# Ten picked columns of 56 in place of eight in the gathers of three graph layers

## The diff under test

The number of picked columns in a chunk goes from 8 to 10, and that of the gathered ones from 48 to 46. One temporary of the index preparation, which for 10 columns no longer fits beside another in a line of 512 words, moves to the start of another buffer.

```diff
-PICKS = 8
+PICKS = 10
 POOLED = JC - PICKS
...
                 s = lines[0][:, 0:NQ]
-                whole_part = lines[1][:, NQ:2 * NQ].bitcast(I32)
+                whole_part = dst_rows[:, 0:NQ].bitcast(I32)
                 link(ts(whole_part, s, 1.0 / LOW, None, ALU.mult))
```

## The program it belongs to

```python
def _L1_gnn_ref(h, attn_w, src, dst):          # attention
    e = (h @ attn_w[:d])[src] + (h @ attn_w[d:])[dst]
    e = jnp.where(e >= 0, e, LEAKY_SLOPE * e)
    m = jax.ops.segment_max(e, dst, num_segments=N)
    ex = jnp.exp(e - m[dst])
    alpha = ex / jax.ops.segment_sum(ex, dst, num_segments=N)[dst]
    return jax.ops.segment_sum(h[src] * alpha[:, None], dst, num_segments=N)

def gcn_conv(x, W, b, row, col, n_nodes):      # called twice, relu after each
    xw = x @ W
    norm = dinv[row] * dinv[col]
    return jax.ops.segment_sum(norm[:, None] * xw[row], col, num_segments=n_nodes) + b
```

## The kernel as it stood

| what | value |
|---|---|
| time, median of 3 runs | 11796.68 us (11781.13 to 11800.73) |
| profiled execution, its own time | 11808.45 us |
| its span | 11806.6 us |
| TensorE busy | 7106.5 us (60%) |
| VectorE busy | 6746.2 us (57%) |
| ScalarE busy | 3396.5 us (29%) |
| GpSimd busy | 8419.4 us (71%) |
| mean granted TensorE clock | 0.795 |
| chain that ended last | POOL 52%, issue 22%, DVE 14%, PE 5%, ACT 5% |

### Profiler output for the unedited kernel

One profiled execution on the slowest core, in us unless ns is written; L12 is line 12 of the kernel. 1 busy time (PEld: TensorE's weight loads), 2 busy tenths in 40 slices (PEclk: granted clock), 3 DMA queues, 4 the chain that ended last, 5 costly groups with the idle time before them and its releaser, 6 DMA issues.

```text
span 11806.6 us, 125772 instructions
## 1 busy us (share of the span) xinstructions
PE 7106.5 (60%) x37048; PEld 3946.3 (33%) x37048; DVE 6746.2 (57%) x11923; ACT 3396.5 (29%) x11008; POOL 8419.4 (71%) x8378
## 2 busy tenths in 40 slices
PE   2289999436666603666666666654666655666661
PEld 2155555213333301333333333332333323333331
DVE  9623332235555534999999999974444442444442
ACT  0033343100000003777777777760000001000000
POOL 6777777577777767767676767647777775777776
PEclk9976665568888856999999999987888875888886
DMA  3144554111111111111111111101111111111111
GB/s 124 16 60 65 65 67 53 29 22 31 31 31 31 31 35 23 27 27 27 27 24 31 24 30 24 30 15 30 29 29 29 29 29 24 29 29 29 29 29 27
DMA packets 914587, 405.38 MB, mean 34 GB/s; under 512 B 755049, under 2 KB 884982, under 8 KB 913901
## 3 DMA queue, kind: packets, MB, share of 16 engines
q1 hardware_dynamic: 658730, 269.24, 10.5%
q0 software_dynamic: 255424, 131.17, 7.9%
HBM read 229.87 MB, written 169.99 MB: 34 GB/s over the span
## 4 chain that ended last, share of the span: by engine, by line
POOL 52%; issue 22%; DVE 14%; PE 5%; ACT 5%; DMA 1%; DVEq 1%; ACTq 0%; POOLq 0%; SPq 0%
POOL zin L482 32%; POOL ea L482 6%; ACT prod L744 4%; POOL fetched L482 4%; DVE prod L1486 3%; DVE fetched L1496 3%; PE psum L944 3%; DVE att L1496 3%; POOL spread L487 2%; POOL dst_rows L482 2%; POOL att L482 2%; POOL qtemp L482 2%; DVE zout L1158 2%; DVE zin L1183 1%; PE psum L949 1%
## 5 line engine op out<-in xcount | busy, mean ns | idle before, releaser
L482 POOL DMA_INDIRECT zin<-table,idx x5600 | 5471.0, 977 | 1746.5 <-issue 1634.5
L887 PE MATMUL psum<-zin,dst_rows 128*128 128x448 bf16 (+1 forms) x14112 | 3011.8, 371 | 1905.4 <-DVE dst_rows L1278 1902.2
L887 PEld LDWEIGHTS psum<-zin,dst_rows 128*128 128x128 bf16 x14112 | 1400.5, 101 | 3313.1 <-DVE dst_rows L1278 1943.4
L944 PE MATMUL psum<-wz,tz 128*128 128x400 bf16 x6272 | 1483.4, 364 | 1140.6 <-DVE prod L1486 1138.8
L638 ACT ACTIVATE dst_rows<-ident,rest 128x128 f32<-128x128 f32 x675 | 270.3, 401 | 4128.3 <-PE psum L878 4128.2
L744 ACT ACTIVATE prod<-psum,hid 128x48 f32<-128x48 f32 x6272 | 1257.1, 390 | 99.7 <-PE psum L949 77.0
L1486 DVE TENSOR_TENSOR prod<-psum,hid 128x768 f32<-128x768 f32 x1176 | 1081.5, 947 | 238.5 <-ACT hid L754 201.3
L944 PEld LDWEIGHTS psum<-wz,tz 128*128 128x128 bf16 x6272 | 598.2, 105 | 1758.2 <-DVE prod L1486 1268.0
L1317 DVE TENSOR_TENSOR_SCAN zout<-psum,carry,zin 128x56 f32<-128x56 f32 (+1 forms) x1792 | 425.2, 311 | 1265.5 <-DMA zin<-table,idx 1265.5
L605 ACT ACTIVATE tz<-psum 128x512 bf16<-128x512 bf16 (+4 forms) x1205 | 854.5, 754 | 766.9 <-PE psum L853 408.4
L482 POOL DMA_INDIRECT ea<-table,src_idx x728 | 689.0, 946 | 221.8 <-issue 221.8
(11 more groups left out here) (268 smaller groups left out, 7623.5 us busy)
## 6 DMA issues: line engine op xcount, KB each, us to landing
rows<-zout SPq DMA_DIRECT2D x112, 896.0 KB, 3.9
zin<-table,idx POOLq DMA_INDIRECT x5600
rows<-zout SPq DMA_DIRECT2D x28, 952.0 KB, 3.9
spread<-ea SPq DMA_DIRECT2D x33, 784.0 KB
zin<-in_a SPq DMA_DIRECT2D x28, 896.0 KB
zin<-spread SPq DMA_DIRECT2D x28, 896.0 KB
dst_rows<-spread SPq DMA_DIRECT2D x28, 896.0 KB
ea<-table,src_idx POOLq DMA_INDIRECT x728
```

Source lines behind the costliest of these rows:

```text
L482: return pool.indirect_dma_start(out=dst, out_offset=None, in_=src, in_offset=bass.IndirectOffsetOnAxis(ap=index, axis=0))
L887: ins = pe.matmul(picked_p[odd][:, 0:n], hot_rows[odd][:, way, :], thirds(k)[third][:, way, :], start=(way == 0 and third == 0), stop=(way ...
L944: ins = pe.matmul(y[:, place[j], 1, 0:NB], rows_[1 + r], wz[q][:, NA + r * NB:NA + (r + 1) * NB], start=(r == 0 and q == 0), stop=(r == 1 ...
```

## Expected

The prediction took GpSimd's gathers to bound attention and both convolutions, with the added picks fitting into waits on other engines. From 11796.7 us it took off 209 us, giving 11588 us, 8 times in 10 between 11572 and 11618 us.

## Timing with the edit

The edit saved 1.7% of the run time.

| | before | with the change |
|---|---|---|
| time, median of 4 runs | 11798.70 us (11781.13 to 11803.67) | 11588.21 us (11586.58 to 11592.04) |
| ratio to before | 1 | 0.9825, 95% interval 0.9808 to 0.9842 |
| profiled execution's span | 11806.6 us | 11587.8 us |

The kernel became 210.5 us faster by the medians, 1.75% by the ratio; the ratio's interval stands for some 186 to 227 us. The page of the kernel after begins with the busy time of each engine, and in its fourth part gives the chain that ended last, as shares of the span.

The account below looks back on a forecast made before the run.

Parts of the forecast that it names:

- GpSimd sets the pace in these layers: In attention and both convolutions, GpSimd's gathers of 1.245 us each fill the stretches; a chunk of 48 takes 59.75 us.
- The size of the saving: On GpSimd's path, two gathers fewer save 2.49 us a chunk, over 84 chunks in three layers 209 us.
- the added picks fit into VectorE's waits: Two picks, 8.9 us in attention; a chunk's slack falls from 23.03 to about 12 us (convolution), 19.33 to 8 (attention).
- The longer list of picked indices: 25% longer, made on VectorE three times at most; with the moved temporary a few us, mostly hidden behind gathers.
- The tail: At the end of each layer, the scans of the last chunk stay as they were.
- The way to a slower kernel that was named: TensorE staying at its slow first-pick speed: chunk 74 us, kernel about 12990 us; held unlikely, slower given 0.02.

## Looking back

### Why the prediction was right, and what in it was off

In the three changed layers the work goes in 28 chunks of 56 columns each. A column is either gathered, by one indirect DMA that GpSimd issues, or picked from a table in SBUF by matmuls on TensorE and work on VectorE.

The main cause: in these three layers a chunk lasts as long as GpSimd needs to issue its gathers, 1.25 us each, and the change takes two of them out of each of 84 chunks. With two gathers of each chunk left out, their columns holding old contents, and nothing else changed, the kernel took 11577.55 us (0.9811 of before); with the two picks added and the gathers kept, it took 11794.39 us (0.9997). The change itself took 11588.21 us (0.9825).

- That GpSimd sets the pace in these layers: right. It issues 241 gathers in 300 us before and after, with 0.30 us of issue between two of them, and in attention and both convolutions the stretch from the first gather to the last scans became 69.9, 70.4 and 70.2 us shorter.
- The size of the saving, forecast as 209 us from 1.245 us for a gather, measured as 210.5 us in the three stretches: slightly under. The 1.245 was worked out as 300 us divided by 241, a count that takes in gathers cut by the ends of the stretch. From start to start they are 1.25 us apart, and 168 of them are 210.0 us.
- That the forecast of 11588 us and the median of 11588.21 us agree to a fraction of a us is luck: the forecast started from a median of three runs, 11796.7 us, where four runs gave 11798.7, and these 2 us too little made up for a saving taken 1.5 us too small.
- That the added picks fit into VectorE's waits, which were to fall to about 12 us in a convolution and 8 us in attention: right. In the same stretches waits of 11.88 and 8.23 us were measured after, from 23.03 and 19.33.
- The longer list of picked indices was expected three times at most, at a few us in all. It is made twice, once for attention and once for both convolutions. Its first step, for instance, took 0.305 to 0.393 us against 0.276 to 0.369. The first time it lies beside indirect DMAs that GpSimd was issuing anyway, the second time beside GpSimd's wait for the table to be stored and the first gathers. The kernel with the picks added and the gathers kept took 0.9997 of before (interval 0.9987 to 1.0006), so all that was added costs some 7 us at most. The tail stayed: the last 32 scans of a convolution took 7.31 us in both.
- The way to a slower kernel that was named, a TensorE whose clock stays low after its waits, did not come. That the clock makes the first pick after a wait long fits the rows: it took 7.01 us before and 6.88 us after at a granted clock of 0.58 and 0.59, mostly the lower level (1.2 GHz), and the next pick 4.14 us after at 1.00, the higher one (2.4 GHz). With less idle time between, the granted clock rose, from 0.84 to 0.93 in the stretch of attention and from 0.81 to 0.87 in that of the convolution. This clock is not where the gain came from: with the added picks and all old gathers the mean clock was 0.828, and the time that of before.
- What does make a kernel with more picks slower is their length and not the clock. With 14 picks and 42 gathers the clock was granted in full (1.00 in both stretches), and the kernel took 11950.9 us, 1.37% more than before: a chunk had become 64.88 us in attention and 59.79 us in a convolution, set by TensorE and VectorE, and GpSimd waited 12.8 and 7.6 us a chunk for its next indices.

### What to carry to other kernels

When two engines share one kind of work, moving pieces from the one that sets the pace to the one that waits gains the slow engine's price for each piece, until the other's wait is used up; read that wait in the timeline of the stretch, for each layer, and divide it by what a piece takes from it: its own time, plus what the shorter stretch takes off. Here, in attention, VectorE waited 19.33 us in a chunk with eight picks; picks come 4.44 us apart and a gather taken out shortens the chunk by 1.25 us. That gives room for about three more picks, an estimate that leaves out the higher clock. Two more made the kernel faster, six more made it slower than before; nothing between was measured. Run both halves of such a change by themselves: the one without the other shows at once which of them carries the time.

### What was not expected of the hardware

In the first convolution, TensorE's first pick after a wait of 12.04 us was nearly as slow as after 23.19 us: 6.88 against 7.01 us, where the following ones took about 4.14. Halving the wait hardly helped the first pick. With 14 picks the rows show a granted clock of 1.00 over 300 us in both kinds of layer, TensorE being busy for 97 and 99% of them: that is the higher of its two levels, 2.4 GHz. TensorE's waits there were at most 1.0 us long in attention and 0.4 us in the convolution.
